# A new order of the engines' work in a decoder kernel's loop, and cross-attention values from one matmul

## What was changed

VectorE's list in an iteration changes most. The first half of the maxima comes directly behind the first residual (x1), ahead of the shared expert's sum, and the second half behind that sum; the second residual (x2), the statistics of norms 1 and 2 (each norm has a statistics tile of its own now) and the router's best experts come behind the second maxima, between the steps that make the negated maxima (mstack). The last steps of norm 1, with the tile xn2, come around the keys' rotation, ahead of the copy of xn3T. On TensorE the shared expert's up-projection moves from ahead of the transposes of xn2 to behind the first half of the product with the values, and waits for the first half of the probabilities alone. On ScalarE the copy of xn2T moves from behind the router's exponentials to directly behind the second half of the probabilities, and norm 2's reciprocal root goes ahead of norm 1's. The cross-attention's values come from one matmul (context as it is, not with each sequence's keys doubled), and four copies over 64 partitions x 128 elements place them, in place of two of 64 x 256. The router's prefix sums go to bank 7 instead of bank 5. The extra waits of past_wait go.

```diff
                         sp.wait_ge(S["v_done"], n - 1)
-                    for hp in range(2):
-                        sp.dma_start(ctxV[:, :, hp, :], ctxT[:, bass.ds((n - 1) * P, P)].rearrange("c (s k) -> c s k", s=2)) \
-                            .then_inc(S["ctxV_in"], 16)
+                    sp.dma_start(ctxV[:], ctxT[:, bass.ds((n - 1) * P, P)]).then_inc(S["ctxV_in"], 16)
                 if n == 1:
...
                     probabilities(c, 1)
+                if live(1):
+                    act.wait_ge(S["xn2Tp_done"], b + 1)
+                    act.activation(xn2T[:], B6[:, 0:D], ACT.Copy).then_inc(S["xn2T_ev"], 1)
                 if live(0):
...
                                        by_rows(xwq_in)[:, cv, :, :, :], ACT.Copy).then_inc(S["xwq_set"], 1)
-                if live(1):
-                    act.wait_ge(S["xn2Tp_done"], b + 1)
-                    act.activation(xn2T[:], B6[:, 0:D], ACT.Copy).then_inc(S["xn2T_ev"], 1)
                 if early(n) is not None:
...
                     act.preload_act_table_set("natural_log_exp_and_others")
-                if live(0):
-                    rsqrt(1, a)
                 if live(2):
                     rsqrt(2, c)
+                if live(0):
+                    rsqrt(1, a)
                 if more(n):
                     next_xn1T(n + 1)
                 if live(1):
                     act.wait_ge(S["v_done"], b + 1)
                     if first(b):
                         act.wait_ge(S["vblk_set"], 6)
-                    for hp in range(2):
-                        r = slice(64 * hp, 64 * hp + 64)
-                        act.activation(vblk[r, :, :, :].rearrange("p b c m -> p (b c m)")
-                                       .rearrange("p (g a m) -> p g a m", a=4, m=16)[:, :, 0:4:3, 8 * hp:8 * hp + 8],
-                                       B5[r, :].rearrange("p (g a h d) -> p g a h d", a=2, h=2, d=HD)[:, :, :, hp, :],
-                                       ACT.Copy).then_inc(S["vblk_ev"], 1)
+                    for s_ in range(2):
+                        for hp in range(2):
+                            act.activation(vblk[64 * hp:64 * hp + 64, s_, :, :].rearrange("p c m -> p (c m)")
+                                           .rearrange("p (g a m) -> p g a m", a=4, m=16)[:, :, 0:4:3, 8 * hp:8 * hp + 8],
+                                           B5[64 * s_:64 * s_ + 64, 0:D].rearrange("p (g a h d) -> p g a h d", a=2, h=2, d=HD)
+                                           [:, :, :, hp, :], ACT.Copy).then_inc(S["vblk_ev"], 1)
                 if live(1):
...
-                held = hold(dve, t + 1)
-                past_wait(dve)
-                dve.wait_ge(S[LN[k]["bn"]], held)
-                dve.bn_aggr(ln[k][0][:], st[:]).then_inc(S[LN[k]["agg"]], 1)
+                dve.wait_ge(S[LN[k]["bn"]], t + 1)
+                dve.bn_aggr(ln[k][0][:], st[k][:]).then_inc(S[LN[k]["agg"]], 1)
             def ln_stats(k, t):
-                dve.bn_stats(st[:], tile_of(xres, t)).then_inc(S[LN[k]["bn"]], 1)
-                ln_aggregate(k, t)
+                dve.bn_stats(st[k][:], tile_of(xres, t)).then_inc(S[LN[k]["bn"]], 1)
...
                         dve.wait_ge(S["c1_in"], 176)
-                    dve.bn_stats(st[:], tile_of(xres, n + 1)).then_inc(S["bn0"], 1)
-                if more(n):
+                    ln_stats(0, n + 1)
                     ln_aggregate(0, n + 1)
...
                     dve.tensor_tensor(tile_of(xres, a), B7[:, 0:D], xbo[:], op=ALU.add).then_inc(S["x1_done"], 1)
-                    held = hold(dve, a + 1)
-                    past_wait(dve)
-                    dve.wait_ge(S["x1_done"], held)
-                    ln_stats(1, a)
+                if live(1):
+                    maxima(b, 0)
                 if early(n) is not None:
                     shared_sum(early(n))
                 if live(1):
-                    maxima(b, 0)
+                    maxima(b, 1)
                 if live(2):
                     dve.wait_ge(S["wout_done"], c + 1)
                     dve.wait_ge(S["xbout_done"], c + 1)
                     dve.tensor_tensor(tile_of(xres, c), B6[:, 0:D], xbout1[:], op=ALU.add).then_inc(S["x2_done"], 1)
-                if live(3):
-                    after_for_max(d, 9)
-                    dve.max(etop[:], msc[:]).then_inc(S["r_step"], 1)
-                if live(2):
-                    held = hold(dve, c + 1)
-                    past_wait(dve)
-                    dve.wait_ge(S["x2_done"], held)
-                    dve.bn_stats(st[:], tile_of(xres, c)).then_inc(S["bn2"], 1)
-                if live(3):
-                    after_for_max(d, 10)
-                    dve.max_index(eidx[:], etop[:], msc[:]).then_inc(S["eidx_done"], 1)
-                    dve.reduce_sum(wsum[:], etop[:, 0:TOPK], AX.X).then_inc(S["ws_step"], 1)
-                if live(2):
-                    ln_aggregate(2, c)
-                if live(1):
-                    maxima(b, 1)
+                if live(1):
                     dve.wait_ge(S["max_done"], 2 * b + 2)
                     dve.tensor_scalar(mstack[:, :, 0:8], mS[:], -1.0, None, ALU.mult).then_inc(S["mhi_done"], 1)
-                if live(0):
-                    ln_step1(1, a)
+                if live(2):
+                    dve.wait_ge(S["x2_done"], c + 1)
+                    ln_stats(2, c)
                 if live(1):
                     dve.wait_ge(S["mhi_done"], b + 1)
                     dve.scalar_tensor_tensor(mstack[:, :, 8:16], mS[:], -1.0, mstack[:, :, 0:8], ALU.mult, ALU.subtract) \
                         .then_inc(S["mlo_done"], 1)
-                if live(0):
-                    ln_step2(1, a)
+                if live(2):
+                    ln_aggregate(2, c)
+                if live(0):
+                    dve.wait_ge(S["x1_done"], a + 1)
+                    ln_stats(1, a)
+                if live(3):
+                    after(d, 9)
+                    dve.max(etop[:], msc[:]).then_inc(S["r_step"], 1)
+                if live(0):
+                    ln_aggregate(1, a)
+                if live(3):
+                    after(d, 10)
+                    dve.max_index(eidx[:], etop[:], msc[:]).then_inc(S["eidx_done"], 1)
+                    dve.reduce_sum(wsum[:], etop[:, 0:TOPK], AX.X).then_inc(S["ws_step"], 1)
                 if drain(n, 2):
...
                 if live(0):
+                    ln_step1(1, a)
                     dve.wait_ge(S["kp_done"], a + 1)
                     if first(a):
                         dve.wait_ge(S["table_step"], 3)
                     else:
                         dve.wait_ge(S["kT_done"], a)
+                    ln_step2(1, a)
                     rope(B7, kr, ks, a, "ks_done")
                     ln_step3(1, a)
+                    ln_step4(1, a, xn2, "xn2_done")
                 if live(2):
...
                     dve.wait_ge(S["pre_done"], d + 1)
-                    dve.tensor_tensor(slotE[:], B5[:, 0:E], base_e[:], op=ALU.add).then_inc(S["slotE_done"], 1)
+                    dve.tensor_tensor(slotE[:], B7[:, 0:E], base_e[:], op=ALU.add).then_inc(S["slotE_done"], 1)
                     if d < T - 1:
                         dve.tensor_tensor(macc[:], macc[:], sel[:], op=ALU.add).then_inc(S["macc_done"], 1)
-                if live(0):
-                    ln_step4(1, a, xn2, "xn2_done")
                 if drain(n, 2):
...
                     pe.wait_ge(S["vT1_ev"], a + 1)
-                    if live(3) and not first(d):
-                        pe.wait_ge(S["slotE_done"], d)
-                    elif live(2):
-                        pe.wait_ge(S["vblk_ev"], 2 * b)
+                    if live(2):
+                        pe.wait_ge(S["vblk_ev"], 4 * b)
                     elif not first(a):
...
                     last.then_inc(S["gate_done"], 1)
-                if drain(n, 2):
-                    pe.wait_ge(S["prob_done"], 2 * c + 2)
-                    shared_up(INLOOP)
-                if early(n) is not None:
-                    if first(early(n)):
-                        pe.wait_ge(S["sw_in"], 32)
-                    pe.wait_ge(S["prob_done"], 2 * c + 2)
-                    shared_up(early(n))
                 if live(1):
...
                     pe.wait_ge(S["prob_done"], 2 * c + 1)
-                    pe.wait_ge(S["vblk_ev"], 2 * c + 2)
+                    pe.wait_ge(S["vblk_ev"], 4 * c + 4)
                     if live(0):
                         pe.wait_ge(S["v1_ev"], a + 1)
                     else:
                         pe.wait_ge(S["o2T_ev"], c)
                     av(0)
+                if drain(n, 2):
+                    shared_up(INLOOP)
+                if early(n) is not None:
+                    if first(early(n)):
+                        pe.wait_ge(S["sw_in"], 32)
+                    pe.wait_ge(S["prob_done"], 2 * c + 1)
+                    shared_up(early(n))
                 if live(1):
...
```

(61 more changed lines are left out.)

## The computation

```python
x = x + attn(layernorm(x), Wq, bq, Wk, bk, Wv, bv, Wo, bo)
x = x + xattn(layernorm(x), ctx, pos, pos, Wq, Wkv, Wout, bout)
x = x + ffn(layernorm(x), gate_w, expert_up_w, expert_down_w, shared_up_w, shared_down_w)

def xattn(x, ctx, pos, ctx_pos, Wq, Wkv, Wout, bout):
    q = rope(heads(x @ Wq), pos)
    k, v = split(ctx @ Wkv)
    k, v = rope(heads(k), ctx_pos), heads(v)
    w = softmax(q @ k.T / sqrt(8))
    return (w @ v) @ Wout + bout

def ffn(x, ...):
    cw = combine_weights(softmax(x @ gate_w.T))   # best 4 experts out of the best 2 groups, normalized
    out = sum(cw[:, e] * (swiglu(x @ expert_up_w[e].T) @ expert_down_w[e].T) for e in range(16))
    return out + swiglu(x @ shared_up_w.T) @ shared_down_w.T
```

## Baseline

| what | value |
|---|---|
| time, median of 3 runs | 686.13 us (682.53 to 687.56) |
| the profiled execution's own time, and its span | 679.99 us, 678.1 us |
| busy: PE, PEld, DVE, ACT, POOL | 546.6, 431.6, 357.8, 256.6, 275.9 us |
| chain that ended last | PE 63%, DVE 10%, issue 7%, ACT 7%, SPq 6%, DMA 5% |
| granted TensorE clock, mean | 0.929 |

### One profiled run, no edit

The page is one execution under the profiler, slowest core; times in us unless marked ns, Lnnn a source line. Parts: engine busy times, 40 slices in busy tenths (PEclk is TensorE's granted clock), DMA queues, the critical chain, the costliest instruction groups (busy, mean ns, idle before and its releaser), DMA issues.

```text
span 678.1 us, 18080 instructions
## 1 busy us (share of the span) xinstructions
PE 546.6 (81%) x6298; PEld 431.6 (64%) x6299; DVE 357.8 (53%) x1306; ACT 256.6 (38%) x707; POOL 275.9 (41%) x274
## 2 busy tenths in 40 slices
PE   2068889888898898887787878769999999999950
PEld 1056778777777777775666767546666666666730
DVE  4545756787767877687777354212233322333225
ACT  2354324644455445544324430223333333333310
POOL 1412213524354344534434322134555555555640
PEclk9569888999999999999989687989999999999975
DMA  8520220222123221222334001475656665656549
GB/s 263 181 82 15 61 60 35 95 70 87 47 83 93 62 84 45 94 78 78 94 96 148 35 26 49 130 133 91 104 96 97 101 102 100 96 96 104 96 81 337
DMA packets 63413, 64.86 MB, mean 96 GB/s; under 512 B 16240, under 2 KB 57456, under 8 KB 63216
## 3 DMA queue, kind: packets, MB, share of 16 engines
q1 hardware_dynamic: 48608, 43.55, 21.5%
q0 software_dynamic: 14448, 19.31, 17.6%
q10 hardware_dynamic: 288, 1.05, 0.5%
HBM read 35.66 MB, written 28.23 MB: 94 GB/s over the span
## 4 chain that ended last, share of the span: by engine, by line
PE 63%; DVE 10%; issue 7%; ACT 7%; SPq 6%; DMA 5%; POOL 1%; DVEq 0%; POOLq 0%; ACTq 0%
PE scores L1352 12%; PE scores L1361 12%; PE scores L1145 6%; PE bank L1209 5%; PE scores L1099 5%; PE bank L1085 5%; DVE mS L975 4%; PE bank L1073 3%; ACT probT L544 3%; PE bank L1133 2%; PE scores L1368 2%; PE bank L1155 2%; PE scores L1123 2%; DMA gate_s<-in_gate 1%; PE bank L1227 1%
## 5 line engine op out<-in xcount | busy, mean ns | idle before, releaser
L1352 PE MATMUL scores<-up_s,xn1T 128*128 x316 | 106.9, 461 | 0.7 <-ACT xn1T L647 0.7
L467 POOL DMA_INDIRECT routed<-xrow,sloti x64 | 63.5, 992 | 77.8 <-DVE sloti L814 63.2
L1361 PE MATMUL scores<-down_s,xn2T 88*128 x316 | 90.4, 409 | 2.6 <-DVE cosT L1041 1.8
L492 POOL DMA_INDIRECT acc<-cosT,sinT x40 | 62.4, 1560 | 73.0 <-DVE cosT L1041 60.7
L451 POOL TENSOR_TENSOR kT<-kr,ks 128x256 f32<-128x256 f32 x16 | 11.6, 726 | 166.9 <-DVE ks L982 166.9
L492 POOL DMA_INDIRECT acc<-cosT,probT x39 | 60.7, 1555 | 43.0 <-DVE cosT L1041 32.3
L1361 PEld LDWEIGHTS scores<-down_s,xn2T 88*128 88x128 f32 x316 | 54.3, 191 | 22.0 <-issue 16.1
L1352 PEld LDWEIGHTS scores<-up_s,xn1T 128*128 128x128 f32 x316 | 54.0, 191 | 17.8 <-issue 1.2
L1145 PE MATMUL scores<-xn3T_all,sup_s 128*128 128x128 f32 x384 | 53.8, 302 | 11.9 <-DVE saT L822 7.0
L1145 PEld LDWEIGHTS scores<-xn3T_all,sup_s 128*128 128x128 f32 x384 | 50.4, 214 | 13.8 <-DVE saT L822 7.4
L655 ACT ACTIVATE xn2T<-scores 88x256 f32<-88x256 f32 x79 | 30.0, 380 | 74.4 <-PE scores L1368 74.4
(11 more groups left out here) (208 smaller groups left out, 1126.6 us busy)
## 6 DMA issues: line engine op xcount, KB each, us to landing
up_s<-in_upw SPq DMA_DIRECT2D x16, 352.0 KB
sinT<-routed SPq DMA_DIRECT2D x40, 136.5 KB, 2.5
probT<-routed SPq DMA_DIRECT2D x39, 136.5 KB, 2.5
acc<-zeros SPq DMA_DIRECT2D x34, 128.0 KB
down_s<-in_downw SPq DMA_DIRECT2D x16, 176.0 KB
routed<-pad SPq DMA_DIRECT2D x17, 136.5 KB
ctxV<-in_ctxT SPq DMA_DIRECT2D x32, 64.0 KB, 2.2
xn3T_all<-acc SPq DMA_DIRECT2D x4, 512.0 KB, 6.3
```

The source lines that it names most:

```text
L467: pool.indirect_dma_start(routed, bass.IndirectOffsetOnAxis(ap=sloti[:, k:k + 1], axis=0), xrow[:], None).then_inc(S["scattered"], 16)
L492: pool.indirect_dma_start(acc[k % 2], bass.IndirectOffsetOnAxis(ap=xg[k][:, D:D + 1].bitcast(I32), axis=0), y[k], None, compute_op=ALU.add ...
L1352: last = pe.matmul(SB[0][:, 0:2 * INTER], xgT[:, h * P:h * P + P], up_s[:, bass.ds(e, 1), h, :].rearrange("p a n -> p (a n)"), start=h == ...
L1361: last = pe.matmul(SB[1][:, 0:D], aT[:, h, :], down_s[:, bass.ds(e, 1), h, :].rearrange("p a n -> p (a n)"), start=h == 0, stop=h == 1)
```

## Measured

New time over old: 1.0142, so slower.

The changed kernel takes 687.46 us (median of 20 runs, 683.16 to 692.05), the kernel before 684.87 us (20 runs, 672.17 to 691.12). The ratio of the two is 1.0142, with a 95% interval of 1.0109 to 1.0174: slower by 1.4%. By the medians of all runs it is slower by 0.4%; the ratio is larger because it leaves out the runs of the kernel before that lie over 1.5% above its fastest, 14 of the 20, and the profiled execution of the kernel before (679.99 us; of the changed kernel 688.95 us) is one of the quicker ones. The forecast was 676 us, with a range of 667 to 690 us: the time lies inside the range, but the kernel became slower and not faster.

A forecast was written before the change was run, and what follows sets the result against it. Steady loop bound by one chain crossing TensorE, VectorE and ScalarE; 5 us from shared-tile iterations and 5 to 6 us from others, with some 0.3 us added on ScalarE, gave about 10 us off 686.13: likeliest 676 us, range 667 to 690.

The forecast's parts named there:

- the turned scores start 1.5 us earlier: Steady loop, iteration with a shared tile: maxima directly behind the first residual let TensorE's turned scores start some 1.5 us earlier.
- the subtraction comes 0.3 us later, counted from the second half of the maxima: VectorE: norm statistics and second residual, now behind the second maximum, put the router's subtraction 0.3 us later relative to the maxima.
- the up-projection's new place costs 0.6 us: TensorE: the shared up-projection, which hid the router's subtraction, now comes behind the transposes waiting for it: about 0.6 us more.
- 0.6 us are saved in an iteration with a shared tile: Steady loop, iterations with a shared-expert tile: net gain of 0.6 us in each of 9, 5 us in all.
- 1.2 us are saved in the iterations behind them, which have no shared tile: Iterations without a shared tile: about 1.2 us stay, over 4 full and a partial one or two, 5 to 6 us.
- the first iterations: Loop start: not priced separately; iterations without a shared tile gain about 1.2 us each, 5 to 6 us in all.
- The other side that was named: ScalarE's waits reach VectorE's router work, adding 1 us to each of 15 iterations; near 694 us; slower by over 1%: 0.18.

## Review

### Why the prediction was wrong

The main cause first. The change took the shared expert's up-projection from ahead of the transposes of xn2 to behind them on TensorE's list. Those transposes wait for the router's subtraction on VectorE, and the up-projection had been the work that TensorE did meanwhile. With that one move undone and all else changed, the kernel took 656.03 us, 31.4 us less than with it and 3.9% less than before the change (ratio 0.9612, 0.9536 to 0.9689); with that move alone in the kernel before, it took 702.86 us, 2.6% more (ratio 1.0263, 1.0188 to 1.0338). So the rest of the change, VectorE's order with the new values and ScalarE's order, is together a gain (no run took these apart), and the place of one block of matmuls turned it into a loss. That the time lies within the range stated, 667 to 690 us, is luck: the place of the up-projection was priced at 9 x 0.6 = 5.4 us and is worth 31.4 us (by the spans, 27 of them in the iterations that hold it), and the rest at some 15 us and is worth 28.1 (684.12 - 656.03), two misses that nearly cancel.

- **That the turned scores start 1.5 us earlier** was right. From the end of the first scores to the start of the turned ones it was 249.93 - 244.53 = 5.40 us before, and is 247.48 - 243.65 = 3.83 us after; TensorE's wait for the maxima, 16.2 us in all between 97 and 400 us, fell to 0.4 us.
- **That the subtraction comes 0.3 us later, counted from the second half of the maxima,** was too little. From their end to its end it was 235.33 - 228.25 = 7.08 us, and is 232.02 - 223.56 = 8.46 us: 1.4 us more. Over half of the difference is one small operation, the sum of the selections, 128 x 16 numbers. It takes 0.16 us where GpSimd has no key product beside it, and took 0.76 us (median) before; now it starts just behind the start of that product and takes 1.51 us, to within 0.03 us of the product's end (230.83 and 230.80 us). The Trainium skill, in "SBUF — State Buffer", section "Who interferes with whom", says that a VectorE instruction with two SBUF inputs and a GpSimd instruction that reads SBUF hold a shared port one after the other, whole instructions at a time. The trace agrees: 1.51 us beside the product, 0.16 us without. Moving the sum away made no iteration shorter: the next operation with two SBUF inputs waited instead, 1.07 us in place of 0.23; the standstill fell to 1.58 us, but the mean clock between 97 and 290 us fell too, from 0.89 to 0.86, and an iteration took 23.87 us.
- **That the up-projection's new place costs 0.6 us** was the step that failed, in size and in kind. I priced a wait alone, and without a row for it. The rows of before give more: TensorE was free for the up-projection at 234.59 - 0.49 = 234.10 us, and to a subtraction ending at 235.33 + 0.3 us it has 1.5 us to wait, 1.0 more than the 0.49 it waited there already. The wait became 2.17 us without a matmul in each iteration, and behind it the granted clock falls: the up-projection takes 4.2 to 4.6 us in most of these iterations, at a mean clock of 0.63 in one of 4.57 us, where it took 2.94 us before. With the standstill filled by eight useless matmuls, every wait kept, the clock stayed at 2.4 GHz, the up-projection took 2.94 us and the kernel 670.05 us, 17.4 us less. So of the 23.76 - 20.67 = 3.09 us that the place of the up-projection costs an iteration, the clock is 2.02 and the wait itself 1.07 us. The Trainium skill has this in "TensorE: Matmul & The Clock Gate", section "HAM oscillation — how this bites in real kernels": a stall inside a loop can send the clock to half in every pass, and the next matmuls begin cold. The trace agrees in kind, with the half clock once in each iteration; the page's example stalls for some 3 to 5 us in each pass, here the stall is 2.17 us.
- **That 0.6 us are saved in an iteration with a shared tile** thus turned into a loss of 2.14 us (21.62 to 23.76 us), 17.1 us over eight.
- **That 1.2 us are saved in the iterations behind them, which have no shared tile,** failed too: 60.25 us before and 62.04 us after for three, 0.6 us more each. The transposes wait for the same, later subtraction there, 2.17 us in place of 1.37, and the mean clock over these iterations is 0.89 in place of 0.97. The place of the up-projection has no part in it: with the up-projection put back the three take 62.21 us. Here the work that the change put behind the second half of the maxima costs the time, the step that I sized at 0.3 us.
- **What was right in sign, and too small,** are the first iterations: up to iteration 3 the changed kernel is 11.3 us ahead, and the kernels that keep its order, with the up-projection put back, the standstill filled or the sum moved, come by there at 79.08, 79.39 and 79.44 us against 79.43 us, while the kernel before and the one with the move alone need 90.71 and 92.16 us. Part of that can be the clock, 0.90 on average from 42 to 60 us before and 1.00 after; how much, I did not separate. An earlier stretch of half clock, from about 18 to 42 us before and not after, has little part in it: the first residual of iteration 0 comes at 37.07 us before and 36.17 us after.
- **The other side that was named**, ScalarE's waits reaching VectorE's router work, did come, but it isn't what costs the time. VectorE waits for the first softmax's exponentials 9.8 us in 8 times between 97 and 290 us, and did not before the change. With the up-projection put back it waits longer there, 13.4 us in 9 times, and an iteration takes 20.67 us all the same.

The last 3.0 us of the 9.0 between the two profiled spans lie behind iteration 15. That part of the span lies between 325.6 and 332.8 us over the six kernels profiled, in no order that follows the edits; the 3.0 us stay unexplained.

### What to carry to other kernels

Before a block of matmuls is moved, ask what it hides: find the wait that ends while it runs, and put the block ahead of the first instruction that needs that wait, not behind it. Price idle time of TensorE inside a loop twice, as the wait and, as a possibility with a chance of its own, as the slower matmuls behind it; a run that fills the idle time with useless matmuls tells the two apart. When a small VectorE operation grows beside a GpSimd one, look at which operation stands next in line before moving it.

### What the runs showed of the hardware that I had not expected

A standstill of TensorE of 1.36 to 2.17 us in an otherwise busy iteration of some 24 us was followed by half clock in every iteration with a shared tile, in the changed kernel and in the kernel before with the up-projection moved alone. A standstill of 1.37 us in the kernel before, in the same place of iterations without a shared tile, was followed by half clock in one of three. Matmuls on data of no use in place of a standstill of 2.17 us kept the clock in full and made the kernel 17.4 us faster. An addition of 128 x 16 numbers on VectorE took 0.16 us alone and 1.51 us beside a GpSimd product of 1.89 us, and ended with it.
